# Gram fills and quartets of transposes in twos, two copies moved to VectorE, one tile's moves on two queues

### What does this kernel compute?

```
e = stack([tbl_f[ids[:, f]] for f in range(26)], axis=1)       # 512 x 26 x 128
combined = concatenate([dense[:, None, :], e], axis=1)          # 512 x 27 x 128
inter = einsum('bfd,bgd->bfg', combined, combined)              # Gram matrix of each sample
z = concatenate([dense, inter[:, iu, ju]], axis=1)              # 128 + 351 pairs
h = concatenate([z, dense], axis=1)                             # 607
h = maximum(h @ W_top1 + b_top1, 0)                             # 512
h = maximum(h @ W_top2 + b_top2, 0)                             # 256
y = h @ W_top3                                                  # 1
```

### Which lines change?

TensorE's list takes quartets of transposes and Gram fills of tiles 0 and 1 in twos, with more picked chunks between; layer 1's chunks are put between the last quartet of tiles 2 and 3 and their fills. VectorE takes the copy of pass 6 (`COPIED_BY_DVE`) and the copy of quartet (1, 1), both between one-hots of pass 8. ScalarE's queue takes three of tile 2's eight moves from SyncE's.

```diff
+        EVACUATED_BY_DVE = [NQ + 1] + list(range(2 * NQ, TILES * NQ))
+        COPIED_BY_DVE = A_PASSES - 2
...
+        def wait_picked_copied(engine, n):
+
+            if n > COPIED_BY_DVE:
+                engine.wait_ge(picked_copied_dve, 1)
+                n -= 1
+            engine.wait_ge(picked_copied, n)
...
-                for b in (1, 4, 2, 3, 0, 5, 6, 7) if t < LAST else (1, 4, 0):
+                for b in ((1, 4, 2, 3, 0, 5, 6, 7), (1, 4, 2, 3, 0, 5, 6, 7), (1, 4, 0, 5, 6), (1, 4, 0))[t]:
                     move_block(sp, t, b)
...
                 if p >= 2:
-                    pe.wait_ge(picked_copied, p - 1)
+                    wait_picked_copied(pe, p - 1)
...
             pick(2)
+            pick(3)
             transpose_quartet(0, 0)
-            pick(3)
             transpose_quartet(0, 1)
             pick(4)
             transpose_quartet(0, 2)
             transpose_quartet(0, 3)
             pick(5)
+            pick(6)
             transpose_quartet(1, 0)
-            pick(6)
             transpose_quartet(1, 1)
             pick(7)
...
             pick_next(8, 0)
             pick_next(8, 1)
             transpose_quartet(1, 2)
+            transpose_quartet(1, 3)
             pick_next(8, 2)
+            pick_next(8, 3)
             gram_fill(0, 0)
-            pick_next(8, 3)
-            pick_next(8, 4)
             gram_fill(0, 1)
-            transpose_quartet(1, 3)
-            pick_next(8, 5)
-            pick_next(8, 6)
+            for c in range(4, 8):
+                pick_next(8, c)
             gram_fill(0, 2)
-            pick_next(8, 7)
+            gram_fill(0, 3)
             pick_begin(9)
-            pick_next(9, 0)
-            gram_fill(0, 3)
-            pick_next(9, 1)
-            pick_next(9, 2)
+            for c in range(0, 4):
+                pick_next(9, c)
             gram_fill(1, 0)
+            gram_fill(1, 1)
             transpose_quartet(2, 0)
-            pick_next(9, 3)
-            pick_next(9, 4)
-            gram_fill(1, 1)
-            pick_next(9, 5)
-            pick_next(9, 6)
+            for c in range(4, 8):
+                pick_next(9, c)
             gram_fill(1, 2)
+            gram_fill(1, 3)
             transpose_quartet(2, 1)
-            pick_next(9, 7)
-            gram_fill(1, 3)
             layer1_dense_of_first_two()
             transpose_quartet(2, 2)
-            for c in range(KC):
-                layer1_pairs(0, c)
+            layer1_pairs(0, 0)
+            layer1_pairs(0, 1)
             transpose_quartet(2, 3)
+            layer1_pairs(0, 2)
             gram_fill(2, 0)
             gram_fill(2, 1)
...
             transpose_quartet(3, 2)
+            layer1_pairs(2, 0)
+            layer1_pairs(2, 1)
             transpose_quartet(3, 3)
-
-
-            gram_fill(3, 0)
-            gram_fill(3, 1)
-            for c in range(KC):
-                layer1_pairs(2, c)
-            gram_fill(3, 2)
-            gram_fill(3, 3)
+            layer1_pairs(2, 2)
+
+
+            for k in range(FILLS):
+                gram_fill(3, k)
...
+            def copy_picked(p):
+                g, samples = passes[p]
+                n, first, width = len(groups[g]), FIRST_PICK + groups[g][0], samples.stop - samples.start
+                dve.wait_ge(picked, p + 1)
+                dve.tensor_copy(feat[:, samples, first:first + n],
+                                picked_ps[p % 2][:, 0:n, 0:width].rearrange("d a s -> d s a")).then_inc(picked_copied_dve, 1)
...
-            make_onehots(8)
-            make_onehots(9, 0, 2)
+            make_onehots(8, 0, 2)
+            evacuate(1, 1)
+            make_onehots(8, 2, 5)
+            copy_picked(COPIED_BY_DVE)
+            make_onehots(8, 5)
+            make_onehots(9, 0, 3)
             copy_gram(0, 0)
-            make_onehots(9, 2, 4)
             copy_gram(0, 1)
-            make_onehots(9, 4, 6)
+            make_onehots(9, 3, 6)
             copy_gram(0, 2)
+            copy_gram(0, 3)
             make_onehots(9, 6)
-            copy_gram(0, 3)
             copy_gram(1, 0)
+            copy_gram(1, 1)
             evacuate(2, 0)
-            copy_gram(1, 1)
-            copy_gram(1, 2)
-            evacuate(2, 1)
             dve.wait_ge(weights_loaded, 16 * N_WEIGHT_DMAS)
             dve.tensor_tensor(w_dense_sb[:, 0, :], w_dense_sb[:, 0, :], w_dense_sb[:, 1, :], ALU.add).then_inc(weights_summed, 1)
+            copy_gram(1, 2)
             copy_gram(1, 3)
+            evacuate(2, 1)
...
-            copy_gram(3, 0)
-            copy_gram(3, 1)
             relu1(2)
-            copy_gram(3, 2)
-            copy_gram(3, 3)
+            for k in range(FILLS):
+                copy_gram(3, k)
...
             copy_picked(5)
+            make_onehot(7)
             evacuate(1, 0)
-            make_onehot(7)
-            copy_picked(6)
-            evacuate(1, 1)
             make_onehot(8)
             copy_picked(7)
...
             for k in range(FILLS):
                 copy_gram(2, k)
+
+            act.wait_ge(gram_copied_act, FILLS * LAST)
+            act.wait_ge(gram_copied_dve, FILLS * LAST)
+            for b in (2, 3, 7):
+                move_block(nc.scalar, LAST - 1, b)
             relu1(1)
-            copy_gram(3, 0)
-            copy_gram(3, 1)
             relu1(2)
-            copy_gram(3, 2)
-            copy_gram(3, 3)
+            for k in range(FILLS):
+                copy_gram(LAST, k)
```

More of the change, by code:

```diff
@@ L203, in dlrm_tower @@
         picked_copied = sem("picked_copied")
+        picked_copied_dve = sem("picked_copied_dve")
         dense_copied = sem("dense_copied")
@@ L230, in dlrm_tower, with wait_all_evacuated @@
         N_WEIGHT_DMAS = 4
-        ACT_EVACUATIONS = 2 * NQ
+        EVACUATED_BY_DVE = [NQ + 1] + list(range(2 * NQ, TILES * NQ))
+        COPIED_BY_DVE = A_PASSES - 2
         def wait_evacuated(engine, m):
-            if m >= ACT_EVACUATIONS:
-                engine.wait_ge(evacuated_dve, m - ACT_EVACUATIONS + 1)
+            by_dve = sum(d <= m for d in EVACUATED_BY_DVE)
+            if m in EVACUATED_BY_DVE:
+                engine.wait_ge(evacuated_dve, by_dve)
             elif m >= 0:
-                engine.wait_ge(evacuated_act, m + 1)
+                engine.wait_ge(evacuated_act, m + 1 - by_dve)
+        def wait_all_evacuated(engine, t):
+            by_dve = sum(d < NQ * (t + 1) for d in EVACUATED_BY_DVE)
+            if by_dve > 0:
+                engine.wait_ge(evacuated_dve, by_dve)
+            engine.wait_ge(evacuated_act, NQ * (t + 1) - by_dve)
+        def wait_picked_copied(engine, n):
[3 more added lines that the diff above has]
+            engine.wait_ge(picked_copied, n)
         def quartet(q):
@@ L405, in gram_fill @@
                 if k == 0:
-                    wait_evacuated(pe, NQ * (t + 1) - 1)
-                    pe.wait_ge(picked_copied, A_PASSES if t < TILES // 2 else PASSES)
+                    wait_all_evacuated(pe, t)
+                    wait_picked_copied(pe, A_PASSES if t < TILES // 2 else PASSES)
                     pe.wait_ge(dense_copied, 1)
@@ L428, in layer1_dense_of_first_two @@
                 pe.wait_ge(dense_loaded, 16)
-                pe.wait_ge(picked_copied, PASSES - 1)
+                wait_picked_copied(pe, PASSES - 1)
                 for n in range(N1):
@@ L464, in layer2 @@
                 if m == 0:
-                    pe.wait_ge(picked_copied, PASSES)
+                    wait_picked_copied(pe, PASSES)
                 for n in range(N2):
@@ L660, in _ @@
                     make_pass_of_two(p)
-            make_onehots(8)
-            make_onehots(9, 0, 2)
+            make_onehots(8, 0, 2)
[4 more added lines that the diff above has]
+            make_onehots(9, 0, 3)
             copy_gram(0, 0)
-            make_onehots(9, 2, 4)
             copy_gram(0, 1)
-            make_onehots(9, 4, 6)
+            make_onehots(9, 3, 6)
             copy_gram(0, 2)
+            copy_gram(0, 3)
             make_onehots(9, 6)
-            copy_gram(0, 3)
             copy_gram(1, 0)
+            copy_gram(1, 1)
             evacuate(2, 0)
-            copy_gram(1, 1)
-            copy_gram(1, 2)
-            evacuate(2, 1)
             dve.wait_ge(weights_loaded, 16 * N_WEIGHT_DMAS)
             dve.tensor_tensor(w_dense_sb[:, 0, :], w_dense_sb[:, 0, :], w_dense_sb[:, 1, :], ALU.add).then_inc(weights_summed, 1)
+            copy_gram(1, 2)
             copy_gram(1, 3)
+            evacuate(2, 1)
             evacuate(2, 2)
+            evacuate(2, 3)
             relu1(0)
-            evacuate(2, 3)
             copy_gram(2, 0)
@@ L796, in _ @@
             nc.scalar.copy(feat[:, :, DENSE], dense_sb[:]).then_inc(dense_copied, 1)
-            evacuate(0, 0)
             make_high(4)
@@ L802, in _ @@
             copy_picked(3)
+            evacuate(0, 0)
             evacuate(0, 1)
@@ L819, in _ @@
             evacuate(1, 2)
+            evacuate(1, 3)
```

(5 more changed lines are left out.)

### What did one profiled run look like?

How to read it: one execution, slowest core, us unless ns; L and a number is a source line. 1 busy time by engine, 2 the same in 40 slices (tenths; PEclk the granted TensorE clock), 3 DMA queues, 4 the chain that set the end, 5 groups by cost and what they waited for, 6 DMA issues and landing times.

```text
span 107.7 us, 2648 instructions
## 1 busy us (share of the span) xinstructions
PE 100.4 (93%) x1048; PEld 88.4 (82%) x1048; DVE 73.1 (68%) x153; ACT 56.2 (52%) x98; POOL 67.0 (62%) x67
## 2 busy tenths in 40 slices
PE   3999999799999999999999999896999969999992
PEld 3986767578878779989999998796999959997970
DVE  4599999999799999999765453623554555252111
ACT  5396989990899919986447423302422204240131
POOL 3477888778777777889777777777677500006000
PEclk9999999999999999999999999999999999999999
DMA  2999999999822899710121233133122310001100
GB/s 58 293 350 370 407 390 385 403 350 345 294 62 52 285 348 387 239 30 0 49 55 49 65 91 93 46 86 91 51 55 67 94 37 6 0 6 43 30 0 1
DMA packets 7950, 16.33 MB, mean 152 GB/s; under 512 B 1933, under 2 KB 3969, under 8 KB 7938
## 3 DMA queue, kind: packets, MB, share of 16 engines
q1 hardware_dynamic: 5755, 12.15, 32.0%
q0 software_dynamic: 1888, 3.69, 12.2%
q10 hardware_dynamic: 295, 0.33, 1.3%
HBM read 15.37 MB, written 0.00 MB: 143 GB/s over the span
## 4 chain that ended last, share of the span: by engine, by line
PE 84%; DVE 8%; issue 2%; DMA 2%; SPq 1%; POOL 1%; ACT 1%; DVEq 0%; POOLq 0%
PE picked_ps L351 40%; PE gram_ps L419 16%; PE picked_ps L458 9%; PE picked_ps L475 5%; PE transposed_ps L401 5%; PE gram_ps L492 4%; DVE onehot_dve L586 3%; DVE table_lo L591 3%; DMA wanted_sb<-tables_sb 2%; PE picked_ps L432 2%; PE gram_ps L458 1%; DVE feat L625 1%; PE transposed_ps L487 1%; PE picked_ps L444 1%; SPq L264 1%
## 5 line engine op out<-in xcount | busy, mean ns | idle before, releaser
L333 POOL DMA_INDIRECT rows<-tbl,ids_sb x56 | 64.3, 1148 | 19.5 <-issue 16.8
L351 PE MATMUL picked_ps<-onehot_dve,table_hi 128*128 128x512 f32 (+1 forms) x114 | 37.3, 352 | 1.2 <-DVE table_lo L591 0.9
L351 PE MATMUL picked_ps<-onehot_dve,table_lo 128*128 128x512 f32 (+1 forms) x114 | 35.5, 338 | 0.0
L586 DVE TENSOR_SCALAR onehot_dve<-wanted_sb,row_small 128x512 fp32r<-128x512 int32 (+1 forms) x63 | 32.0, 555 | 1.8 <-DMA wanted_sb<-pick_ids 1.1
L351 PEld LDWEIGHTS picked_ps<-onehot_dve,table_hi 128*128 128x128 f32 x114 | 21.6, 190 | 5.4 <-issue 1.9
L351 PEld LDWEIGHTS picked_ps<-onehot_dve,table_lo 128*128 128x128 f32 x114 | 21.4, 188 | 2.4 <-DVE table_lo L591 0.3
L757 ACT COPY tables_sb<-gram_ps 27x216 f32<-27x216 f32 x32 | 10.8, 338 | 21.4 <-PE gram_ps L419 19.0
L631 DVE COPY tables_sb<-gram_ps 27x216 f32<-27x216 f32 x32 | 12.3, 383 | 10.9 <-PE gram_ps L419 9.0
L419 PE MATMUL gram_ps<-feat 128*64 128x54 f32 x512 | 17.5, 224 | 1.7 <-DVE feat L625 1.7
L419 PEld LDWEIGHTS gram_ps<-feat 128*64 128x64 f32 x512 | 15.9, 138 | 3.5 <-DVE feat L625 2.2
L591 DVE TENSOR_TENSOR table_lo<-tables_sb,table_hi 128x512 fp32r<-128x512 f32 (+1 forms) x24 | 16.7, 694 | 0.0
(11 more groups left out here) (43 smaller groups left out, 70.7 us busy)
## 6 DMA issues: line engine op xcount, KB each, us to landing
tables_sb<-pick_tables SPq DMA_DIRECT2D x10, 512.0 KB, 5.6
wanted_sb<-pick_ids SPq DMA_DIRECT2D x4, 512.0 KB, 5.9
rows<-tbl,ids_sb POOLq DMA_INDIRECT x56, 4.8
wanted_sb<-pick_ids SPq DMA_DIRECT2D x3, 256.0 KB, 5.8
w_pairs_sb<-w_pairs SPq DMA_DIRECT2D x1, 768.0 KB, 8.4
tables_sb<-pick_tables SPq DMA_DIRECT2D x1, 640.0 KB, 8.4
tables_sb<-pick_tables SPq DMA_DIRECT2D x2, 256.0 KB, 4.1
w_dense_sb<-w_dense SPq DMA_DIRECT2D x1, 512.0 KB, 6.4
```

Of the source, the lines that this page charges most:

```text
L333: pool.indirect_dma_start(rows[t % (TILES - 1)][:, f, :], None, tables[f], bass.IndirectOffsetOnAxis(ap=ids_sb[:, t * NG + f:t * NG + f + ...
L351: last = nc.tensor.matmul(picked_ps[p % 2][:, a, 0:width], part[g % 2][:, a * n + c, :], onehot[:, a, 0:width], start=c == 0 and part is t ...
L586: dve.tensor_scalar(onehot_dve[m % DVE_RING][:, 0:n, 0:width], wanted[i][:, 0:n, samples], row_numbers(g)[:, c:c + 1], None, ALU.is_equal) ...
```

### What were the times without the change?

| What | Value |
|---|---|
| median of 3 runs | 109.4 us (109.33 to 109.85) |
| profiled execution | 109.51 us, span 107.7 us |
| TensorE matmul busy (PE) | 100.4 us, 93% of the span |
| VectorE busy (DVE) | 73.1 us, 68% |
| ScalarE busy (ACT) | 56.2 us, 52% |
| GpSimd busy (POOL) | 67.0 us, 62% |
| granted TensorE clock | full in each of the 40 slices |
| chain that ended last | PE 84%, DVE 8% |

### What was predicted before the run?

TensorE, busy for 93% of the span, was taken to bound the kernel. The terms -3.0 (new order), +1.6 (stall) and +0.5 (ScalarE's moves) gave -0.9 us: 108.5 us, range 107.0 to 110.0.

### Faster or slower?

New time over old: 1.0043, so close to no change.

The changed kernel took 110.01 us (median of 21 executions, 109.26 to 111.5), the kernel before 109.17 us (median of 21, 108.71 to 109.85) beside it. In 9 of the 21 the granted TensorE clock averaged 0.984 and the time was 111.1 to 111.5 us; the comparison leaves these out (the other twelve have a median of 109.6 us) and gives a ratio of 1.0043, 95% interval 1.0026 to 1.0060: slower by about 0.5 us.

What follows compares the result with a forecast made beforehand.

Steps and rivals of the forecast that it cites:

- the stall: Start of pass 8: TensorE waits for VectorE's copy of pass 6, worked out at 2.0 us, entered in the sum as 1.6.
- ScalarE's moves: ScalarE's queue: three moves, at 1.28 us each by its two before, may hold tile 1's relu back by 0.5 us.
- The saving of 3.0 us by the new order of TensorE: TensorE's list: about 1.1 us from pairs of fills and some 1.9 us from removed waits, together 3.0 us.
- 1.9 was forecast for both: Ahead of tiles 2 and 3's fills and the dense products: layer 1 chunks and earlier summed weights save some 1.9 us.
- 1.1 was forecast for fills: Tiles 0 and 1: four pairs of Gram fills, each saving about 0.3 us, make about 1.1 us.
- the discount: Stall at pass 8: 1.5 us, not 2.0, if the first quartet's later place puts VectorE ahead (an estimate).
- The strongest way to the other side: Whole kernel: stall a full 2.5 us, ScalarE's moves 1.2, half of the waits stay, giving 110.2 us; slower had 0.21.
- the waits: TensorE: 1.7 us for quartet copies ahead of tiles 2 and 3's fills, 0.4 ahead of the dense products.

### Why was the prediction wrong?

The kernel became 0.43% slower (interval 0.26 to 0.60%), where 108.5 us, 0.9 us below the 109.4 of before, was forecast. **The main cause is the copy of pass 6 on VectorE: it stands behind five one-hots of pass 8 in VectorE's list, TensorE may not begin pass 8 before it, and the wait of 2.1 us reaches the end whole.** With only the two copies given back to ScalarE the changed kernel took 107.1 us against 109.6; with that one copy put ahead of the one-hots, and nothing taken off VectorE, it took 107.63 us (the kernel before took 109.46 beside that run, 109.17 beside the changed kernel). The prediction had named each mechanism; what failed is the size of two terms of its sum, the stall (1.6 us, measured 2.5) and ScalarE's moves (0.5 us, measured 1.0).

- *The saving of 3.0 us by the new order of TensorE: right, in part by luck.* With the new order alone the kernel took 106.14 us, against 109.16 before. By its trace 0.4 us came from the summed weights being ready earlier and 2.0 from layer 1 standing in the gaps ahead of the fills of tiles 2 and 3 (1.9 was forecast for both); 1.3 more in the stretch of tiles 0 and 1 is put down to fills and quartets in twos (1.1 was forecast for fills). That makes 3.7, of which 0.5 us, not foreseen, was lost before pass 8.
- *The stall, worked out at 2.0 us but entered in the sum as 1.6: here the prediction failed.* Half of the error is the discount. It supposed that moving the first quartet of transposes behind pass 3 would put VectorE up to 0.5 us ahead. That quartet had filled a gap: TensorE waits there for VectorE's low part of a table, 0.89 us with the quartet in front and 1.31 without it, and goes on at 19.64 and at 19.62 us. So nothing was freed, and VectorE reached the last one-hots of pass 7 0.26 us later, not earlier (46.73 against 46.47 us; in all six traces with the new order 46.66 to 47.17). The other half is the stall itself. The copy took 1.01 us where a quartet copy's 0.69 was put in, and ended at 51.5 us, not 51.1. The wait of 2.1 us and what goes with it cost 2.5 us in the changed kernel, and the two copies alone, in the kernel before, cost 2.3 (ratio 1.0210).
- *ScalarE's moves, forecast at 0.5 us, without a working: half of the true size.* With the moves the relu of tile 1 starts 3.5 us after ScalarE's last copy, without them 2.1 us after it, and with them layer 2 waits 1.0 us. Two kernels that differ in the moves alone took 107.1 and 106.14 us. The three issues took 3.25 us, less than three times the 1.28 us that the prediction read from the trace of before, so it was not their length that was put too low.
- *The sum.* From the kernel before to the new order alone, then with the moves, then with the copies, the steps are -3.0, +1.0 and +2.5 us. As steps from one end to the other they must add up to what was measured. What shows that the stall is not swallowed later is that the copies cost about as much, 2.3 us, when they are put into the kernel before. The strongest way to the other side was given as 110.2 us, from a stall of 2.5, moves at 1.2 and half of the waits staying. Its two costs were close, but the waits went; and its own terms come to about 111 us (109.4 - 3.0 + 2.5 + 1.2 + 1.0), to 110.1 only without the waits.
- *Not foreseen: the clock.* Behind the same stall one trace of the changed kernel shows a granted clock of 0.64 in the stretch from 51 to 54 us, the other 1.00. The first lost another 1.6 us. Executions of this kind move the median of all 21 from 109.6 to 110.01 us.

That tile 2's moves went to two queues bought nothing: with all eight on one queue, as before, no product of tile 2's layer 1 waited for them.

### What carries over to other kernels?

When a copy that frees a bank is moved to another engine, what counts is less that engine's busy share than what stands ahead of the copy in its list: read when the source is ready, when the consumer will ask, and put the copy between them. Transposes or fills in front of a wait may be hiding it; to move them then saves nothing there (here the wait went from 0.89 to 1.31 us), and their own time is paid elsewhere. DMA issues are work too: on an engine that also computes they belong behind what the critical engine waits for.

### What did the runs show of the hardware that was not expected?

- After the same wait of 2.1 us TensorE went on at the lower of its two levels (1.2 of 2.4 GHz; granted clock 0.50 from 53 to 55 us) in one trace of the changed kernel and in one of the same kernel with its moves back on one queue, and at full clock in another trace of the changed kernel. At the lower level products of 256 columns started 0.21 us apart, at full clock 0.12. The Trainium skill (TensorE: Matmul & The Clock Gate, "What's actually happening") says that the clock has these two levels and that it is at the lower one after the engine has been idle; the first two traces agree, and the third shows that a wait of this length need not bring it there. Of 30 executions of kernels with this wait 13 had a mean clock of 0.984 or 0.985; of the 26 without it whose clock is on record, one had. That one, of the changed kernel with the copies back on ScalarE, was not traced, and took 3.6 us more than the other three. What decides it was not found.
- Three moves of 36, 28 and 2 KB kept ScalarE from its next work for 3.25 us, between 0.67 and 1.69 us each. The Trainium skill (Trainium Kernel Development and Optimization, "Key Constraints") says that DMAs issued from SyncE, ScalarE and GpSimd run on the same 16 engines, and that to issue from several engines only saves issue time. The runs agree: the second queue removed no wait, and its issue time fell on an engine that had other work.
- VectorE's copy of 128x512 from PSUM to `feat` took 1.01 us for pass 6 (two picked features of 256 samples), and 0.68 us for a quartet (four transposed features of 128 samples). Neither the shape nor the engine alone explains it: in the kernel before, ScalarE's copies of that same shape took 1.06 and 1.04 us for passes 6 and 8, which fill columns 23 and 24 of a sample's 32 in `feat`, but 0.66 and 0.60 us for passes 7 and 9, which fill columns 25 and 26. That the place of the columns makes the difference was not tried.
